# A radix search of segment maxima: eight of the next digit's sixteen masks made ahead of the sums, eight behind the digit

### What does this kernel compute?

```python
e = jax.nn.leaky_relu(e_src + e_dst, NEG_SLOPE)
e = e * (1.0 + et_emb[edge_type])
e = e * edge_weight[:, None]
e_max = jnp.zeros((n, h_), x.dtype).at[dst].max(e)
e = jnp.exp(e - e_max[dst])
...
```

### What was edited?

In rounds 0 to 2 the first eight masks of the next digit are made ahead of the wait for this digit's sums, and only the other eight behind the digit. The masks read `g16`, which `halves(k + 1)` has written before both places. The number of masks and all other instructions stay.

```diff
@@ -1586,6 +1586,8 @@
                             last = tt(TAB[:, 0, 1, h], bank(5 + h), f(TAB[:, 0, 0, h]), ALU.subtract)
                         last.then_inc(sem("l1_tab"), 1)
                     filter_low(k + 4)
+                    if k + 1 < NDIG:
+                        columns(0, NQ // 2)
                     dve.wait_ge(sem("l1b_sum"), (k + 1) * NB)
                     nq = uppers(k)
@@ -1597,7 +1599,7 @@
                     chain(dve.tensor_reduce(dig[:, k], sb_.rearrange("p n (q h) -> p n h q", q=nq), AX, ALU.max))
                     if k + 1 < NDIG:
                         ts(dig16[:], dig[:, k], -1.0, 0.0, ALU.add, ALU.max).then_inc(sem("l1b_dig"), 1)
-                        columns(0, NQ)
+                        columns(NQ // 2, NQ)
                     chain(ts(dig[:, k], dig[:, k], -1.0, 0.0, ALU.add, ALU.max))
```

### What does the profiler show before the change?

How to read it: one execution, slowest core, us unless ns; L and a number is a source line. 1 busy time by engine, 2 the same in 40 slices (tenths; PEclk the granted TensorE clock), 3 DMA queues, 4 the chain that set the end, 5 groups by cost and what they waited for, 6 DMA issues and landing times. The chain is left out here.

```text
span 949.8 us, 13734 instructions
## 1 busy us (share of the span) xinstructions
PE 903.4 (95%) x5068; PEld 714.3 (75%) x5068; DVE 658.3 (69%) x1400; ACT 460.2 (48%) x861; POOL 192.8 (20%) x146
## 2 busy tenths in 40 slices
PE   5899998999996999999997999999999999999997
PEld 3666786777874788888876488888888888888873
DVE  8899986877876899999996665555555555555335
ACT  6435324645555778777774143333333333333321
POOL 2000004443462466666760000000000000000000
PEclk9989999999999999999999899999999999999999
DMA  8113323000002343544340200000000000030000
GB/s 291 45 61 133 107 89 108 10 14 12 9 1 100 114 130 113 208 134 131 102 123 29 61 23 12 12 12 12 12 11 12 12 12 12 12 144 1 1 1 22
DMA packets 28140, 58.12 MB, mean 61 GB/s; under 512 B 4421, under 2 KB 5029, under 8 KB 26921
## 3 DMA queue, kind: packets, MB, share of 16 engines
q1 hardware_dynamic: 28072, 57.24, 18.1%
HBM read 39.91 MB, written 17.32 MB: 60 GB/s over the span
## 5 line engine op out<-in xcount | busy, mean ns | idle before, releaser
L824 PE MATMUL PS<-MSG,EN 128*128 128x512 f32 x512 | 203.5, 397 | 4.7 <-DVE MSG L1736 4.1
L825 PE MATMUL PS<-MSG,EN 128*128 128x512 f32 x512 | 200.7, 392 | 0.0
L824 PEld LDWEIGHTS PS<-MSG,EN 128*128 128x128 f32 x512 | 96.5, 189 | 33.2 <-DVE MSG L1736 8.9
L774 ACT ACTIVATE MSG<-U 128x512 fp32r<-128x512 f32 x64 | 40.6, 634 | 156.0 <-DVE U L1845 156.0
L825 PEld LDWEIGHTS PS<-MSG,EN 128*128 128x128 f32 x512 | 96.7, 189 | 19.8 <-issue 0.2
L1840 DVE TENSOR_TENSOR HT<-U,HT 128x512 fp32r<-128x512 f32 x64 | 44.3, 692 | 95.9 <-ACT U L777 95.9
L1840 DVE TENSOR_TENSOR MSG<-U,MSG 128x512 fp32r<-128x512 f32 x64 | 44.3, 693 | 82.7 <-ACT U L777 82.7
L1208 PE MATMUL PS<-W2S,HT 128*128 128x512 f32 x256 | 99.6, 389 | 0.0
L1209 PE MATMUL PS<-W2S,HT 128*128 128x512 f32 x256 | 99.6, 389 | 0.0
L1210 PE MATMUL PS<-W2S,HT 128*128 128x512 f32 x256 | 99.6, 389 | 0.0
L484 POOL TENSOR_SCALAR ST<-src_row,node_col 128x512 fp32r<-128x512 uint8 x32 | 52.0, 1637 | 198.8 <-PE PS L988 134.7
(11 more groups left out here) (317 smaller groups left out, 1826.1 us busy)
## 6 DMA issues: line engine op xcount, KB each, us to landing
WN<-l_filter_w SPq DMA_DIRECT2D x64, 256.0 KB, 2.7
l_filter_w<-WN SPq DMA_DIRECT2D x32, 256.0 KB, 2.0
l_filter_w<-HT SPq DMA_DIRECT2D x32, 256.0 KB, 2.0
L<-in_ea64T SPq DMA_DIRECT2D x32, 128.0 KB, 2.7
EA<-in_ea20T SPq DMA_DIRECT2D x16, 192.0 KB, 2.5
LW<-in_L_W1ab SPq DMA_DIRECT2D x1, 2048.0 KB, 8.0
WN<-in_L_W SPq DMA_DIRECT2D x2, 1024.0 KB, 5.1
LW<-in_L_W SPq DMA_DIRECT2D x1, 2048.0 KB, 9.3
```

The source lines that it names most:

```text
L774: act.activation(hi, x, ACT.Mish).then_inc(sem(f"l3{kind}_hi"), 1)
L824: pe.matmul(o, lhsT, hi, start=start, stop=False, skip_group_check=skip)
L825: return pe.matmul(o, lhsT, lo, start=False, stop=stop, skip_group_check=skip)
```

### What were the times without the change?

| what | value |
|---|---|
| median of 3 runs | 952.88 us (952.74 to 953.84) |
| profiled execution, its own time | 951.63 us |
| span of the profiled execution | 949.8 us |
| PE busy | 903.4 us, 95% |
| DVE busy | 658.3 us, 69% |
| ACT busy | 460.2 us, 48% |
| POOL busy | 192.8 us, 20% |
| mean granted clock of PE | 0.983 of full speed |

### What was predicted before the run?

Once a digit is out, TensorE was taken as the limit. 952.9 us before, plus 1.6 for the later digit and 1.3 for the lower clock, gave 955.8 us, range 954.0 to 957.4; without the clock's fall, 954.5 us.

### What happened to the run time?

New time over old: 1.0034, so close to no change.

The changed kernel takes 955.24 us (median of 6 runs, 954.57 to 957.08) against 952.78 us for the kernel before (6 runs, 951.79 to 953.84). The ratio is 1.0034, with a 95% interval of 1.0024 to 1.0044: slower by 3.2 us (2.3 to 4.2). The medians themselves lie 2.5 us apart, which is inside that interval.

The account below looks back on a forecast made before the run.

Parts of the forecast that it names:

- 1.6 us of later digit: Round 0: digit 0 and the matches waiting for it come 1.6 us later; first term, +1.6 us.
- 1.3 us of lower clock: TensorE behind the longer gap: about 3.2 us of matches and filter matmuls at half rate, estimated at 1.3 us net.
- Round 0 costs the masks' own 1.6 us: VectorE, round 0: no idle time before the sums' read, so eight moved masks delay digit 0 by 1.6 us.
- The masks taken away behind the digit return nothing: Behind the digit: eight fewer VectorE masks gain nothing, since TensorE sets the length of what follows.
- The prediction's strongest case against itself: VectorE's products pace digit to next sums: round 0's delay cancels, other rounds' 1.25 us become gain; 950.4 us.
- Rounds 1 and 2 add nothing: Rounds 1 and 2: the moved 1.6 us of masks fit before the sums' read and add nothing.
- the prediction's other clause: Rounds 1 and 2: besides VectorE's 1.25 us of idle time, the sums come another 1.6 us later.
- The clock falls behind the longer gap: TensorE's gap before the digit's matches grows from 0.42 to about 2.0 us; 1.2 GHz follows for about 3.2 us.
- The estimate had discounted for matmuls that are not bound by columns: Matches and filter matmuls at half rate: 1.3 us net from about 3.2 us, as not all are bound by columns.
- Nothing downstream absorbs the loss: After the delay: nothing downstream waits for a fixed time, so no absorption was expected.

### Why was the prediction right?

955.8 us was predicted, with a range of 954.0 to 957.4; 955.24 us was measured, a loss of 3.2 us by the ratio (2.5 us between the medians), where 2.9 was forecast. The forecast added up two terms, 1.6 us of later digit and 1.3 us of lower clock, and both mechanisms were found in the trace, each a little dearer.

**The main cause.** In round 0 VectorE comes late to the sums, with no idle time in front of their read, so eight masks put there delay the digit in full, and TensorE, which waits for it, is the engine that sets the length of the way to the next sums. The matches, the matmuls that carry the digit back to the edges, started 1.75 us later. The wait was also long enough for TensorE's clock to fall, which cost another 1.45 us of the stretch to the next sums. Together 3.2 us, of the 3.25 us by which the whole search for the maxima grew in the trace. With the masks moved in round 0 alone the kernel lost 3.7 us (2.5 to 4.9), with them moved in rounds 1 and 2 alone 0.8 us (0 to 1.6).

**Round 0 costs the masks' own 1.6 us.** Right, and 0.15 us short: VectorE's read of round 0's sums had no idle time in front of it, so nothing hid the masks. The masks take 1.6 us, and before the read VectorE also waits for their completion, since `columns` ends in a wait on its last mask. The last mask's end (94.47 + 1.70 = 96.17 us) and the read (96.20 us) stand end to end, where plain instructions overlap by some 0.1 us. With all sixteen masks in front of round 0's read the delay was 3.35 us.

**The masks taken away behind the digit return nothing.** Right. VectorE, lighter by eight masks there, waited 0.64 us for the first matches, and in front of the next sums it idled 2.01 us even after the eight masks moved there, where it had idled 1.25 us before. With the masks moved in round 0 alone it idled 3.56 us there. The prediction's strongest case against itself, that VectorE's products pace this way and the lighter engine pays the delay back, is thereby ruled out: TensorE was busy throughout. From the second sums to the end of the search the time was 45.34 us against 45.29.

**Rounds 1 and 2 add nothing.** Right for the full change, but not because 1.25 us of idle time could take in 1.6 us of masks. What carries it is the prediction's other clause, that the sums come later too, and a count of masks shows it without the delay: between digit 0 and the second sums, and between digit 1 and the third, VectorE still makes sixteen, the eight left behind the digit and the eight moved ones of the next round. With seven unused matmuls that kept the clock up, it idled 1.25 us in front of the second sums, exactly as before the change. In the changed kernel it was 2.01 us, because the lower clock made those sums later still. With the masks moved in rounds 1 and 2 alone, 24 masks stood between digit 0 and the second sums. The moved eight overran the 1.25 us, once, and the search grew by 0.38 us.

**The clock falls behind the longer gap.** Right, where two chances in three had been given to it. Its length was read as 3.2 us and was 3.4; its cost was set at 1.3 us and was 1.45. It fell to 1.2 GHz in all four profiled executions in which TensorE waited over 2 us for the digit: the changed kernel twice, the masks moved in round 0 alone, all sixteen moved. It stayed at 2.4 GHz in both profiled executions in which seven or eight unused matmuls shortened the gap to 1.16 and 0.97 us, and the stretch behind the digit fell from 8.9 to 7.4 us. The second profile of the changed kernel is their control: like theirs its clock was at 1.00 behind the gap in front of the first sums, and it fell all the same behind the digit's gap, 2.77 us there. The Trainium skill, page "TensorE: Matmul & The Clock Gate", section "The HAM clock gate", has 1.2 GHz as the idle array's default, from which activity releases it. The falls behind the long gaps agree with that.

**The filter matmuls and the matches don't pay alike.** The estimate had discounted for matmuls that are not bound by columns. The traces show it: at 1.2 GHz the 48-column matches started every 40 ns in place of 25, a factor of 1.6, and the 512-column filter matmuls every 0.43 us in place of 0.23, a factor of 1.9. The same page of the Trainium skill, section "Wait — 56ns, not 53.3ns?", puts the least distance between two matmuls at about 25 ns however few the columns; the matches at 2.4 GHz stand at that distance.

**Nothing downstream absorbs the loss.** Right for the later digit, less certain for the clock. Counted from the first sums, the changed kernel's span ended 3.4 us later, the search 3.25. But with the clock's fall taken away by the unused matmuls the kernel still lost 2.1 us (0.9 to 3.3) with eight and 3.4 us (2.1 to 4.7) with seven, where 1.8 us were left at the end of the search. In both of their profiles TensorE then worked at 1.2 GHz for 5.5 and 5.0 us behind the next long gap, in place of 3.4, so some of the gain was given back: their spans, counted from the first sums, ended 2.9 and 2.6 us later than before, where the changed kernel's two ended 3.4 and 3.3 us later. So the 1.45 us are shown for the stretch behind the digit, and not for the whole time. Whether a search of that length always does this, or the two executions met it by chance, stays open.

### What carries over to other kernels?

Work that an engine can do while it waits has to be put where the rows show a wait, instance by instance: a loop whose later rounds have 1.1 to 1.3 us of idle time may have none in its first, and there the same move delays everything behind it. Then count the work between one wait and the next, and not only what was moved: if each round gives up eight masks behind its digit and takes over eight of the next round, only the first round gets more work, and it alone has to have the idle time. Before placing a block into a gap, compare its length with the gap's, and ask which engine sets the time behind it: what is taken off the other engine there returns nothing. When a change lengthens TensorE's wait, look at the granted clock behind it, and add what half the rate does to the matmuls there.

### What did the runs show of the hardware?

A gap of one length did not always bring the clock down. In front of the first sums, ahead of all that was edited, TensorE idled 1.38 to 1.40 us in each of the eight profiled executions. Behind that gap the clock fell to 1.2 GHz in five of them and stayed at 1.00 in three: the second profile of the changed kernel and both with the unused matmuls. The Trainium skill, page "TensorE: Matmul & The Clock Gate", section "The HAM clock gate", says that the point at which the clock changes is not tied to a kernel's start and moves from run to run, which agrees. Later in the same eight executions, about 305 us into the span, TensorE idled 1.41 us and the clock stayed at 1.00 each time; about 312 us into it TensorE idled some 2.1 us and the clock fell each time. So behind 1.4 us a fall may come or not, and every gap of over 2 us that was looked at here brought one.

A fall cost time only where TensorE was the limit. In front of digit 0 the changed kernel's first profile had 3.4 us at 1.2 GHz and its second had none, and in both the matches started 9.36 us after the first sums: VectorE was late either way. Behind digit 0, where TensorE was busy throughout, the same 3.4 us cost 1.45 us.

The length of a fall differed too, behind one and the same gap of 3.6 us: 3.4 us in the kernel before and in the changed one, after TensorE had resumed, and 6.8 us in both kernels with unused matmuls, where the clock fell 1.3 and 1.9 us before TensorE resumed and so 5.5 and 5.0 us of it met work. A gain of 1.4 us in one stage can therefore be partly offset at the next gap, and a timed difference of this size needs the stage's own rows to be understood.
